# The last image's share of a variance taken from squared projections, and a shorter chain of small steps before the second stage

## The chip, the cores and the metric

The kernel runs on one core of a Trainium2 chip. Times are device microseconds (us) of one execution; lower is better. A core has five engines that run their own instruction streams and meet at semaphores: TensorE (PE, matrix products; PEld is its weight load), VectorE (DVE), ScalarE (ACT), GpSimd (POOL), and SyncE (SP), which here issues every DMA. PSUM is the memory that TensorE writes, in 8 banks of 512 f32 for each of 128 partitions.

## The reference, cut to what matters

Two layers on x of shape 32 x 256 x 32 x 32. Layer 0 is a non-local block: three 1x1 projections of each image, a softmax over 1024 x 1024 scores, the weighted sum `y` (128 channels), a projection `wy` of `y` back to 256 channels, a batch norm of `wy` over all images, and the residual. Layer 1 binarizes that, convolves 3x3 with binarized weights, batch norm again, residual.

```python
y = jnp.einsum('bnm,bmc->bnc', f_div_C, g_x)
y = y.transpose(0, 2, 1)
wy = conv1x1(y, Ww, bw)
mean = jnp.mean(wy, axis=(0, 2), keepdims=True)
var = jnp.mean(jnp.square(wy - mean), axis=(0, 2), keepdims=True)
wy_bn = (wy - mean) * jax.lax.rsqrt(var + EPS)
wy_bn = wy_bn * gamma[None, :, None] + beta[None, :, None]
z = wy_bn.reshape(b, c, h, w) + x
```

The batch norm needs the mean and the variance of `wy` over all 32 images before the first value of `z` can be made.

## The kernel before, in words

There are three stages. Phase A (`phase_a`, turns b = -2 to 32, eight steps t in each) makes `y` of every image: scores on TensorE (L1011), their minimum (L706) and the exponent (ACT, L545), the normalized rows split into a high and a low 16-bit part (ACT L521, DVE L710), a DMA transpose of each 128 rows (`pT`, SP, L360), and the weighted sum on TensorE (`y_part`, L937 to L939). A helper `three` makes each product of split operands as three matmuls, lines 937 to 939, so these lines stand for several products and are told apart by their operands. An image's `y` comes in four quarters q of 256 columns: ACT copies a quarter out of PSUM (`y32`, L530), DVE takes its batch statistics (L716, one record of six numbers for each quarter) and its high half (L720), POOL its low half (L474), and SP stores the image to a scratch tensor (L369). Stage B1 (`turn_b1`) reads `y` back, projects it (`wy_again`, 12 matmuls), applies scale and residual on DVE (`z_part`, L855), takes the sign on ACT (L598), packs it (`make_words`, L828), makes four planes of sums (L835 to L842), and convolves half of the output channels (`conv`, 24 matmuls, L1097). DVE sums the result (`add_outer`, L810). Stage B2 convolves the other half and writes the output.

The variance of `wy` is not taken from `wy` itself in phase A. For each image SP transposes `y` (`transpose_y`, L350) and TensorE forms the gram of it, `y` times `y` transposed (`y_gram`, L983, eight matmuls, into bank 7, `M[1]`); DVE adds it up (`add_gram`, L680). In turn b the image b-2 is so treated. The last two images come at the end: image 30 in turn 32 and image 31 after the loop, since its transpose waits for the last quarter.

After the loop a sequence of short dependent steps turns this into the scale `a0` and shift `c0` of the batch norm. DVE reduces the 128 records of statistics to the mean of `y` (`bn_aggr`, L749). TensorE sums the convolution's weights (48 matmuls of one column, L1064), from which DVE makes the biases `m_bias` of the planes (L754 to L759). TensorE projects the mean (L1069, f32). The gram of image 31 comes (L983, L680); DVE joins the two halves of the gram (`second`, L781); TensorE multiplies it by the weights (L1073, f32); DVE multiplies by the weights once more (`w_t`, L784); TensorE sums over channels (L1076, f32). From there DVE runs a fold of operations on 128 x 2 numbers (L787 to L803), each waiting for the one before by a semaphore (`chain`), with one square root on ACT (L558). Then the first `z_part` (L855) runs.

The orders are written out by hand in each engine's stream, and each engine keeps its own order: an instruction that waits holds all that stand behind it on its engine, and a DMA that waits on SP holds the DMAs behind it. Image 0 is projected for stage B1 (`wy_again(0)`) inside turn 32 of phase A, ahead of the last quarter's weighted sum. `fold` and `kfold` are small scratch tiles; `f(i)` is column i of the fold.

Of the kernel before, what the change touches and what calls it, by code (L numbers as in the profile page):

```python
# [45 lines left out]
P = 128  # L46
# [70 lines left out]
def build(nc, x, wgT, wthT, wphT, wwT, bg, bth, bph, bw, gamma0, beta0, w_cin, w_cout, gamma1, beta1, out):  # L117
    with ExitStack() as ctx:
# [79 lines left out]
        def x_part(par, a, c, cols):  # L198
# [38 lines left out]
        M = [psum[:, 6, :], psum[:, 7, :]]  # L237
        K_SUM = psum[:, 5, 0:KT * PLANES].rearrange("p (h a) -> p h a", a=PLANES)
# [18 lines left out]
            sem("mean_ready"), sem("second_ready"), sem("product_done"), sem("w_t_ready"), sem("moments_done"))  # L257
        dve_step, sqrt_ready, var_ready = sem("dve_step"), sem("sqrt_ready"), sem("var_ready")
# [68 lines left out]
        def _(eng):  # L327
# [19 lines left out]
            def transpose_y(b, par):  # L347
                wait_alone(eng, yl_ready, NQ * (b + 1))
                wait_alone(eng, gram_added, b + 1)
                eng.dma_start_transpose(yT[:, :, :], y16[:, par].rearrange("p a n -> p (a n)")).then_inc(yT_ready, 16)  # L350

            def turn(b, par, _):
                for t in range(NT):
# [9 lines left out]
                    if t == 0 and in_batch(b - 2):  # L363
                        transpose_y(b - 2, par)
                    if isinstance(b, int) and (b, t) == (B, 6):
                        transpose_y(B - 1, 1 - par)
                    if t == 6 and in_batch(b - 1):
                        wait_alone(eng, yl_ready, NQ * b)
                        eng.dma_start(y_dram[b - 1], y16[:, 1 - par]).then_inc(y_stored, 16)  # L369
                    if t == 2 and in_batch(b + 3, 2):  # L370
# [75 lines left out]
        def _(eng):  # L446
# [6 lines left out]
            def turn(b, par, _):  # L453
                for t in range(NT):
# [15 lines left out]
                    if t - 1 in Y_EVAC and in_batch(b + Y_EVAC[t - 1][0]):  # L470
                        db, q = Y_EVAC[t - 1]
                        yp, cols = (par + db) % 2, slice(q * QW, (q + 1) * QW)
# [6 lines left out]
            eng.wait_ge(gram_added, B + 1)  # L479
# [9 lines left out]
        def _(eng):  # L489

            eng.wait_ge(warm_ready, 1)
            eng.activation(warm[:, 1:2], warm[:, 0:1], ACT.Exp)

            def turn(b, par, n):
                for t in range(NT):
# [27 lines left out]
                    if t in Y_EVAC and in_batch(b + Y_EVAC[t][0]):  # L523
                        db, q = Y_EVAC[t]
                        count = NQ * (b + db) + q
                        if isinstance(b, int) and b == 0:
# [4 lines left out]
                                       scale=Y_F).then_inc(y32_ready, 1)  # L531
                    if t in X_SPLIT and in_batch(b + 2 + X_SPLIT[t][0]):
# [23 lines left out]

            eng.wait_ge(var_ready, 1)
# [3 lines left out]
            eng.wait_ge(m_bias_ready, 1)  # L561

            def copy_first(half, i, banks):

                wait_count(eng, partial_ready[half], i)
# [68 lines left out]
        def _(eng):  # L634
# [47 lines left out]

            def turn(b, par, _):
                for t in range(NT):
# [23 lines left out]
                    if in_batch(bt):  # L708
# [3 lines left out]
                                                 op1=ALU.subtract).then_inc(plo_ready, 1)  # L712
                    if t - 1 in Y_EVAC and in_batch(b + Y_EVAC[t - 1][0]):
                        db, q = Y_EVAC[t - 1]
                        eng.wait_ge(y32_ready, NQ * (b + db) + q + 1)
                        eng.bn_stats(stats_y[:, NQ * (b + db) + q], y32[:, q % 2])  # L716
                        if q == 0:
                            wait_count(eng, yT_ready, 16 * (b - 1))
                            wait_count(eng, y_stored, 16 * (b - 1))
                        eng.tensor_copy(y16[:, (par + db) % 2, 0, q * QW:(q + 1) * QW], y32[:, q % 2]).then_inc(yh_ready, 1)  # L720
                    if t == (6 if isinstance(b, int) and b == B else 7) and in_batch(b - 2):
# [29 lines left out]
            chain(eng.tensor_scalar(f(6), ch0[:, 1], 2.0, None, ALU.mult))  # L751
            kf = lambda i: kfold[:, :, i]
            eng.wait_ge(k_done, 1)
            chain(eng.tensor_scalar(kfold[:, :, 0:PLANES], K_SUM, -M_F / 2, None, ALU.mult))  # L754
# [392 lines left out]
```

## Time and profile before

| | us |
|---|---|
| median of three runs (lowest to highest) | 1502.41 (1499.96 to 1504.44) |
| the profiled execution, its own time | 1499.28 |
| span of its trace, first to last instruction | 1497.5 |
| mean granted clock, share of full speed | 0.974 |

| engine | busy us | share of the span |
|---|---|---|
| PE | 1383.0 | 92% |
| DVE | 1324.6 | 88% |
| ACT | 1187.4 | 79% |
| POOL | 439.2 | 29% |

The profiled execution ran 1.8 us longer than its trace spans. Phase A ends near 996 us, stage B1 begins near 1010 us, and B2 near 1270 us. The shares are means over stages with different limits; the short steps between phase A and stage B1 are under 1% of the span and show in the page's overview only as a dip in PE's granted clock. They have to be read in the chain of waits and in the timelines of that stretch.

### The profile page before, as it was taken

Reading aid. Unit: us, or ns where it says so; the run is one execution under the profiler, and the core shown is the slowest. Engines: PE = TensorE matmul, PEld = TensorE weight load, DVE = VectorE, ACT = ScalarE, POOL = GpSimd, SP = SyncE. Lnnn points to the kernel's source line nnn. Section 1 sums busy time; section 2 is a strip of 40 time slices with the busy share of each in tenths; the row PEclk is TensorE's granted clock in tenths of the full one; section 3 lists DMA queues with packets and bytes.
Section 4 is the critical chain, followed back from the end, with each engine's and each line's share of the span. In section 5 each row is a group of like instructions: output and inputs, shape, how many; then the busy total and the mean of one; then the engine's idle time right before and its main releaser. Section 6 shows DMA issues by size and latency. Waiting matters only on the chain.

```text
span 1497.5 us, 30697 instructions
## 1 busy us (share of the span) xinstructions
PE 1383.0 (92%) x9148; PEld 823.6 (55%) x9148; DVE 1324.6 (88%) x2202; ACT 1187.4 (79%) x1740; POOL 439.2 (29%) x395
## 2 busy tenths in 40 slices
PE   5999999999999999999999999969999999999920
PEld 2666666666666666666666665544444444444410
DVE  5888899889988998899889999868888888999976
ACT  5888888888888888888888877736777776888866
POOL 4444345434543454345434544210000000000000
PEclk9999999999999999999999999989999999999965
DMA  6988888888888888898888899968999997677789
GB/s 202 192 205 204 210 217 210 205 212 213 210 203 210 217 210 205 209 217 208 204 206 222 208 229 213 228 156 302 332 331 319 333 332 295 220 255 260 260 314 387
DMA packets 656453, 358.08 MB, mean 239 GB/s; under 512 B 605600, under 2 KB 606496, under 8 KB 656160
## 3 DMA queue, kind: packets, MB, share of 16 engines
q1 hardware_dynamic: 656416, 357.63, 87.3%
q8 instruction: 18, 0.29, 0.1%
q14 instruction: 19, 0.16, 0.0%
HBM read 122.69 MB, written 83.89 MB: 138 GB/s over the span
## 4 chain that ended last, share of the span: by engine, by line
PE 84%; DVE 7%; DMA 3%; issue 3%; ACT 2%; POOL 0%; SPq 0%; DVEq 0%; ACTq 0%
PE psum L1097 22%; PE psum L1011 20%; PE psum L937 14%; PE psum L939 13%; PE psum L938 13%; DMA out<-zb 2%; PE psum L983 2%; DVE p L710 1%; DVE p L706 1%; DMA pT<-p 1%; ACT zb L620 1%; DVE zb L928 1%; ACT p L521 0%; ACT raw L598 0%; DVE zb L855 0%
## 5 line engine op out<-in xcount | busy, mean ns | idle before, releaser
L706 DVE TENSOR_SCALAR_CACHE_REDUCE p<-psum 128x1024 f32<-128x1024 f32 x256 | 312.5, 1221 | 78.2 <-PE psum L1011 78.0
L1011 PE MATMUL psum<-tp 128*128 128x512 f16 x1536 | 373.3, 379 | 4.1 <-POOL tp L460 4.1
L710 DVE SCALAR_TENSOR_TENSOR p<-p,rden 128x1024 bf16<-128x1024 f32 x256 | 362.6, 1416 | 4.3 <-ACT p L521 3.8
L545 ACT ACTIVATE p<-psum,shift 128x1024 f32<-128x1024 f32 x256 | 285.0, 1113 | 87.3 <-DVE p L706 86.7
L521 ACT ACTIVATE p<-p,rden 128x1024 f16<-128x1024 f32 x256 | 293.9, 1148 | 71.1 <-DVE rden L689 69.8
L937 PE MATMUL psum<-pT,g 128*128 128x256 f16 x1024 | 279.0, 272 | 22.6 <-issue 21.0
L939 PE MATMUL psum<-pT,g 128*128 128x256 f16 x1024 | 279.0, 273 | 0.0
L938 PE MATMUL psum<-pT,g 128*128 128x256 bf16 x1024 | 279.0, 272 | 0.0
L1011 PEld LDWEIGHTS psum<-tp 128*128 128x128 f16 x1536 | 147.5, 98 | 162.7 <-POOL tp L460 4.3
L474 POOL TENSOR_TENSOR y<-y 128x256 f16<-128x256 f32 x128 | 97.5, 762 | 449.4 <-DVE y L720 449.4
L468 POOL TENSOR_TENSOR x<-x 128x512 bf16<-128x512 f32 x126 | 194.3, 1542 | 23.5 <-ACT x L541 23.5
L1097 PE MATMUL psum<-v_outer,wu 128*128 128x512 fp8e4 x768 | 176.1, 379 | 3.4 <-issue 2.3
L1097 PE MATMUL psum<-v_inner,wu 128*128 128x512 fp8e4 x768 | 176.4, 379 | 0.0
L460 POOL TENSOR_TENSOR tp<-t,tp 128x512 f16<-128x512 f32 x128 | 148.3, 1159 | 86.1 <-DVE tp L701 86.1
L937 PEld LDWEIGHTS psum<-pT,g 128*128 128x128 f16 x1024 | 100.0, 98 | 76.1 <-issue 43.0
L1097 PEld LDWEIGHTS psum<-v_outer,wu 128*128 128x128 fp8e4 x768 | 73.0, 97 | 100.5 <-issue 15.0
L1097 PEld LDWEIGHTS psum<-v_inner,wu 128*128 128x128 fp8e4 x768 | 75.2, 98 | 91.1 <-issue 0.5
L598 ACT ACTIVATE raw<-zb,c 128x512 int8<-128x512 f32 x128 | 88.5, 775 | 41.9 <-DVE zb L855 41.9
L938 PEld LDWEIGHTS psum<-pT,g 128*128 128x128 f16 x1024 | 100.1, 98 | 33.5
L937 PE MATMUL psum<-x,wproj 128*128 128x512 f16 x256 | 97.7, 382 | 11.7 <-DVE ww L653 10.1
L939 PEld LDWEIGHTS psum<-pT,g 128*128 128x128 f16 x1024 | 100.1, 98 | 11.6
L938 PE MATMUL psum<-x,wproj 128*128 128x512 bf16 x256 | 97.5, 381 | 0.0
(133 smaller groups left out, 2271.6 us busy)
## 6 DMA issues: line engine op xcount, KB each, us to landing
xb<-x SPq DMA_DIRECT2D x32, 1024.0 KB, 8.2
z_scratch<-zb SPq DMA_DIRECT2D x32, 1024.0 KB, 10.1
out<-zb SPq DMA_DIRECT2D x64, 512.0 KB, 3.0
x<-x SPq DMA_DIRECT2D x31, 1024.0 KB, 5.9
xb<-z_scratch SPq DMA_DIRECT2D x44, 512.0 KB, 4.8
y_scratch<-y SPq DMA_DIRECT2D x32, 512.0 KB, 2.9
yb<-y_scratch SPq DMA_DIRECT2D x32, 512.0 KB, 5.3
words<-z_scratch SPq DMA_DIRECT2D x17, 512.0 KB, 5.5
```

What stands on the lines that cost most here:

```text
L460: eng.tensor_tensor(tp16[:, 1 - par, j // 2, 1, cols], t32[:, j % 2], tp16[:, 1 - par, j // 2, 0, cols], ALU.subtract).then_inc(tpl_ready, 1)
L468: eng.tensor_tensor(x_part(xp, 1, c // 2, cols), x32[:, xp, c // 2, cols], x_part(xp, 0, c // 2, cols), ALU.subtract).then_inc(xl_ready, 1)
L474: eng.tensor_tensor(y16[:, yp, 1, cols], y32[:, q % 2], y16[:, yp, 0, cols], ALU.subtract).then_inc(yl_ready, 1)
L521: eng.activation(p16[:, nt % RING, 0], p32[:, nt % 2], ACT.Copy, scale=rden[:, nt % 2:nt % 2 + 1]).then_inc(phi_ready, 1)
L545: eng.activation(p32[:, t % 2], S[t % 2].rearrange("p a n -> p (a n)"), ACT.Exp, bias=shift[:, t % 2:t % 2 + 1], scale=SCORE_F, accum_out= ...
L706: eng.tensor_scalar(p32[:, t % 2], S[t % 2].rearrange("p a n -> p (a n)"), -SCORE_F, None, ALU.mult, ALU.min, accum_out=shift[:, t % 2:t % ...
L710: eng.scalar_tensor_tensor(p16_lo[:, nt % RING], p32[:, nt % 2], rden[:, nt % 2:nt % 2 + 1], p16[:, nt % RING, 0], op0=ALU.mult, op1=ALU.s ...
L937: eng.matmul(dst, stat(0), mov(0), start=first, stop=False)
L938: eng.matmul(dst, stat(0), mov(1), start=False, stop=False)
L939: return eng.matmul(dst, stat(1), mov(0), start=False, stop=last)
L1011: last = eng.matmul(S[t % 2][:, h], tp16[:, par, 0, stat, rows], tp16[:, par, 1, mov, h * HALF:(h + 1) * HALF], start=(stat == 0 and mov = ...
L1097: last = eng.matmul(banks[a], wu[:, c, dy, a, half * P:(half + 1) * P], moving(slot, a, dy, c), start=(c == 0 and dy == 0), stop=(c == KT ...
```

## The change

For image 31 no transpose and no gram are made. Instead its `y` is projected right away as in `wy_again`, one quarter at a time (`wy_last`, 2 x 3 matmuls of 256 columns each, into banks 6, 3, 2 and 6), and ACT squares each quarter from PSUM with an accumulated sum (`square_last`, two ACTIVATEs with accumulator each). The first three quarters come inside turn 32, the fourth after the loop. The sums of the squares join the variance in the fold. The low half of the last quarter is made on DVE and not on POOL. The gram of image 30 is transposed earlier (SP, at the end of turn 31, ahead of the last two `pT`) and multiplied earlier on TensorE, in turn 32. DVE's order in turn 32 is written out anew (`turn_after_last`).

The mean of `y` is a sum of the means in the records (`tensor_reduce` over every third number) in place of `bn_aggr`. `second`, the f32 product and `w_t` stand ahead of the last quarter's statistics or beside them. The fold has fewer operations behind the root, and `c0` is made between the first `z_part`s. `wy_again(0)` moves from turn 32 to behind the moments. The sums of the convolution's weights move behind `a0`, and the biases made from them into turns 0 and 1 of stage B1. The table of the square root is loaded in turn 32 by a dummy activation.

```diff
@@ SP
             def transpose_y(b, par):
                 wait_alone(eng, yl_ready, NQ * (b + 1))
-                wait_alone(eng, gram_added, b + 1)
+                if isinstance(b, int) and b == B - 2:
+                    eng.wait_ge(gram_done, b)
+                else:
+                    wait_alone(eng, gram_added, b + 1)
...
-                    if isinstance(b, int) and (b, t) == (B, 6):
-                        transpose_y(B - 1, 1 - par)
                     if t == 6 and in_batch(b - 1):
...
                         eng.dma_start(y_dram[b - 1], y16[:, 1 - par]).then_inc(y_stored, 16)
+                        if isinstance(b, int) and b == B - 1:
+                            transpose_y(B - 2, 1 - par)
@@ POOL
-            eng.wait_ge(gram_added, B + 1)
+            eng.wait_ge(a0_ready, 1)
@@ ACT
+            def square_last(q):
+                eng.wait_ge(last_wy_done, q + 1)
+                for o in range(KT):
+                    eng.activation(last_junk[:, KT * q + o], LAST_WY[q][:, o], ACT.Square,
+                                   accum_out=last_sums[:, o, q:q + 1]).then_inc(last_squared, 1)
...
+                        if isinstance(b, int) and (b, q) == (B, 2):
+                            eng.activation(warm[:, 1:2], warm[:, 0:1], ACT.Sqrt)
+                            for early in range(3):
+                                square_last(early)
...
+            square_last(NQ - 1)
             eng.wait_ge(var_ready, 1)
@@ DVE
+            def turn_after_last():
+                last, slot, k = B - 1, (NT - 1) % 2, NT * B
+                eng.wait_ge(exp_done, k)
+                eng.reciprocal(rden[:, slot:slot + 1], den[:, slot:slot + 1]).then_inc(recip_ready, 1)
+                y_stats(last, 0)
+                y_high(last, 1, 0)
+                add_gram(B - 3)
+                eng.wait_ge(phi_ready, k)
+                eng.scalar_tensor_tensor(p16_lo[:, (NT - 1) % RING], p32[:, slot], rden[:, slot:slot + 1],
+                                         p16[:, (NT - 1) % RING, 0], op0=ALU.mult, op1=ALU.subtract).then_inc(plo_ready, 1)
+                for q in (1, 2):
+                    y_stats(last, q)
+                    y_high(last, 1, q)
+                add_gram(B - 2)
+                eng.wait_ge(gram_added, B)
+                eng.scalar_tensor_tensor(second, gram[:, 1], 2.0, gram[:, 0], op0=ALU.mult,
+                                         op1=ALU.add).then_inc(second_ready, 1)
+                q = NQ - 1
+                eng.wait_ge(y32_ready, NQ * B)
+                y_high(last, 1, q)
+                eng.wait_ge(yh_ready, NQ * B)
+                eng.tensor_tensor(y16[:, 1, 1, q * QW:], y32[:, q % 2], y16[:, 1, 0, q * QW:],
+                                  ALU.subtract).then_inc(last_yl_ready, 1)
+                chain(y_stats(last, q))
...
+            y_means = stats_y[:, :, :].rearrange("p a s -> p (a s)")[:, 1::3]
             eng.wait_ge(yh_ready, NQ * B)
-            eng.bn_aggr(mean_y[:, :], stats_y[:, :, :].rearrange("p a s -> p (a s)")).then_inc(mean_ready, 1)
+            eng.tensor_reduce(mean_y[:, 0:1], y_means, AX.X, ALU.add).then_inc(mean_ready, 1)
+            eng.wait_ge(product_done, 1)
+            eng.tensor_tensor(w_t, M[1][:, 0:C], wwst[:, :], ALU.mult).then_inc(w_t_ready, 1)
...
-            chain(eng.scalar_tensor_tensor(f(9), YB[0][:, 0:KT], 1.0 / (B * N * Y_S * Y_S), f(8), op0=ALU.mult,
+            chain(eng.scalar_tensor_tensor(f(5), YB[0][:, 0:KT], 1.0 / (B * N * Y_S * Y_S), f(8), op0=ALU.mult,
                                            op1=ALU.subtract))
+            eng.wait_ge(last_squared, KT * NQ)
+            chain(eng.tensor_reduce(f(4), last_sums, AX.X, ALU.add))
+            chain(eng.scalar_tensor_tensor(f(9), f(4), WY_F * WY_F / (B * N), f(5), op0=ALU.mult, op1=ALU.add))
             chain(eng.tensor_scalar(f(0), f(9), 0.0, EPS, ALU.max, ALU.add))
...
             root(mean_steps)
-            half_rstd(f)
-            chain(eng.tensor_tensor(f(5), f(3), f(6), ALU.mult))
-            chain(eng.tensor_scalar(a0[:, :], f(5), WY_F, None, ALU.mult))
-            chain(eng.tensor_tensor(f(9), f(8), f(5), ALU.mult))
-            eng.tensor_tensor(c0[:, :], f(9), ch0[:, 2], ALU.add).then_inc(norm0_ready, 1)
+            chain(eng.tensor_tensor(f(2), f(1), f(1), ALU.mult))
+            chain(eng.tensor_tensor(f(3), f(2), f(0), ALU.add))
+            chain(eng.reciprocal(f(4), f(3)))
+            chain(eng.tensor_tensor(f(5), f(4), f(1), ALU.mult))
+            eng.tensor_tensor(a0[:, :], f(5), f(6), ALU.mult).then_inc(a0_ready, 1)
+            eng.wait_ge(a0_ready, 1)
...
                     for i in range(4):
                         z_part(i)
+                        if isinstance(b, int) and (b, i) == (0, 0):
+                            scale_shift_of_z()
+                        if isinstance(b, int) and (b, i) == (0, 1):
+                            shift_of_z()
+                    if isinstance(b, int) and b == 0:
+                        sums_of_weights()
+                    if isinstance(b, int) and b == 1:
+                        biases_of_planes()
@@ PE
+            def wy_last(q):
+                if q == NQ - 1:
+                    eng.wait_ge(last_yl_ready, 1)
+                    eng.wait_ge(last_squared, KT)
+                else:
+                    eng.wait_ge(yl_ready, NQ * (B - 1) + q + 1)
+                cols = slice(q * QW, (q + 1) * QW)
+                for o in range(KT):
+                    last = three(LAST_WY[q][:, o], lambda a: ww16[:, a, o * P:(o + 1) * P],
+                                 lambda a: y16[:, 1, a, cols], True, True)
+                last.then_inc(last_wy_done, 1)
...
                     if isinstance(b, int) and (b, t) == (B, 2):
+                        y_gram(B - 2, B)
                         eng.wait_ge(exp_done, NT * B)
-                        wy_again(0, 0, 0)
-                    if isinstance(b, int) and (b, t) == (B, 4):
-                        y_gram(B - 2, B)
+                        for early in range(3):
+                            wy_last(early)
...
             phase_a(eng, turn)
+            eng.wait_ge(second_ready, 1)
+            eng.matmul(M[1][:, 0:C], second, wwst[:, :], start=True, stop=True).then_inc(product_done, 1)
+            wy_last(NQ - 1)
+            eng.wait_ge(mean_ready, 1)
...
+            wy_again(0, 0, 0)
             eng.wait_ge(wu_ready, 4)
             eng.wait_ge(border_ready, 2)
-            eng.wait_ge(y32_ready, NQ * B)
+            eng.wait_ge(a0_ready, 1)
```

The matmuls of the mean and of the moments (L1069 and L1076 of before) are kept, between `wait_ge(mean_ready, 1)` and `wy_again(0, 0, 0)`; `y_gram(B - 1, B + 1)` and the old places of the product and the moments are gone.

## Rows read from the trace of the kernel before

**Rows 1.** Chain of waits between phase A and stage B1: start us, us, what.

```profile
993.49 0.27 PE psum L937
997.76 3.54 DVE mean_y L749
1001.35 1.01 PE psum L1069 x4
1002.36 1.74 PE psum L983 x8
1006.67 1.03 PE psum L1076 x4
1007.79 0.17 DVE fold L790
1010.18 1.42 DVE zb L855 x2
1027.89 2.76 PE psum L1097 x12
```

**Rows 2.** Busy time by stretch: engines in us, PEclk, DMA share, GB/s.

```profile
1000.00:1001.00 1.00, 0.00 (x0) 0.00 (x0) 1.00 (x1) 0.00 (x0) 0.00 (x0) 0.50 1.05 231
...
1016.00:1017.00 1.00, 1.00 (x5) 0.37 (x4) 1.00 (x2) 0.00 (x0) 0.00 (x0) 0.76 1.05 356
...
1030.00:1038.00 8.00, 8.00 (x39) 3.63 (x37) 7.65 (x13) 6.38 (x11) 0.00 (x0) 1.00 0.93 321
```

**Rows 3.** Timeline of ACT at the end of phase A; idle before in brackets.

```profile
996.31 0.47 ACT L530 ACTIVATE y<-psum,y_shift 128x256 f32<-128x256 f32 x1 [6.48 <-PE psum L939]
996.80 1.28 ACT L558 ACT_TABLE_LOAD   x1
```

**Rows 4.** Timeline of DVE, from the end of phase A into stage B1.

```profile
988.29 1.28 DVE L710 SCALAR_TENSOR_TENSOR p<-p,rden 128x1024 bf16<-128x1024 f32 x1 [1.22 <-ACT p L521]
...
996.81 0.43 DVE L716 BATCH_NORM_STATS2 stats_y<-y 128x6 f32<-128x256 f32 x1 [5.81 <-ACT y L530]
997.16 0.27 DVE L720 CAST y<-y 128x256 f16<-128x256 f32 x1
997.35 0.41 DVE L680 TENSOR_TENSOR gram<-gram,psum 128x256 f32<-128x256 f32 x1
...
1007.98 0.17 DVE L792 TENSOR_SCALAR fold<-fold 128x2 f32<-128x2 f32 x1
1008.30 0.16 DVE L795 TENSOR_TENSOR fold<-fold,ch 128x2 f32<-128x2 f32 x1
...
1014.55 0.44 DVE L828 TENSOR_SCALAR words<-raw 128x1088 uint16<-128x1088 uint16 x1 [1.64 <-ACT raw L598]
```

**Rows 5.** Timeline of PE in the same stretch.

```profile
989.16 0.38 PE L937 MATMUL psum<-yb,ww 128*128 128x512 f16 x1
...
991.53 0.38 PE L939 MATMUL psum<-yb,ww 128*128 128x512 f16 x1
...
996.98 1.34 PE L1064 MATMUL psum<-tens,wu 128*128 128x1 fp8e4 x48
...
1011.08 0.58 PE L937 MATMUL psum<-yb,ww 128*128 128x512 f16 x1 [3.40 <-DVE zb L855]
...
1016.15 2.92 PE L1097 MATMUL psum<-v_inner,wu 128*128 128x512 fp8e4 x12
```

**Rows 6.** Timeline of SP, the issues of its DMAs.

```profile
965.54 1.72 SPq L350 DMA_TRANSPOSE yT<-y  x1
...
984.89 0.57 SPq L369 DMA_DIRECT2D y_scratch<-y  x1
...
986.17 5.00 SPq L360 DMA_TRANSPOSE pT<-p  x2
```

**Rows 7.** DMA issues of 940 to 1030 us: count, median us to landing.

```profile
pT<-p SPq DMA_TRANSPOSE x15, 4.0
```

**Rows 8.** Groups of ACT's instructions: count, busy us, mean ns, idle before.

```profile
L545 ACT ACTIVATION_READ_ACCUMULATOR p<-psum,shift 128x1 f32 x256 | 49.6, 194 | 0.0
```

More of the change, by code:

```diff
@@ L237, in build @@
         M = [psum[:, 6, :], psum[:, 7, :]]
+        LAST_WY = [psum[:, bank, :].rearrange("p (o n) -> p o n", o=KT) for bank in (6, 3, 2, 6)]
+        Y_MEAN = psum[:, 5, KT * PLANES:KT * PLANES + KT]
+        last_sums = fold[:, 1, :, 0:NQ]
+        last_junk = x32[:, 0].rearrange("p k n -> p (k n)").rearrange("p (i n) -> p i n", n=QW)
         K_SUM = psum[:, 5, 0:KT * PLANES].rearrange("p (h a) -> p h a", a=PLANES)
@@ L559, in _ @@
             eng.wait_ge(norm0_ready, 1)
-            eng.wait_ge(m_bias_ready, 1)
             def copy_first(half, i, banks):
+                if isinstance(i, int) and (half, i) == (0, 0):
+                    eng.wait_ge(m_bias_ready, 1)
                 wait_count(eng, partial_ready[half], i)
@@ L990, in wy_again @@
                 for i in range(4):
+                    if isinstance(b, int) and (b, i) == (0, 2):
+                        eng.wait_ge(last_squared, KT * 3)
                     o, h = i // 2, i % 2
@@ L1055, in _ @@
             phase_a(eng, turn)
+            eng.wait_ge(second_ready, 1)
+            eng.matmul(M[1][:, 0:C], second, wwst[:, :], start=True, stop=True).then_inc(product_done, 1)
+            wy_last(NQ - 1)
+            eng.wait_ge(mean_ready, 1)
+            for o in range(KT):
+                last = eng.matmul(Y_MEAN[:, o:o + 1], wwst[:, o * P:(o + 1) * P], mean_y[:, 0:1], start=True, stop=True)
+            last.then_inc(moments_done, 1)
+            eng.wait_ge(w_t_ready, 1)
+            for o in range(KT):
+                last = eng.matmul(YB[0][:, o:o + 1], p32[:, 0, o * P:(o + 1) * P], ones[:, :], start=True, stop=True)
+            last.then_inc(moments_done, 1)
+            wy_again(0, 0, 0)
             eng.wait_ge(wu_ready, 4)
             eng.wait_ge(border_ready, 2)
-            eng.wait_ge(y32_ready, NQ * B)
+            eng.wait_ge(a0_ready, 1)
             for half in range(KT):
@@ L1066, in _ @@
             last.then_inc(k_done, 1)
-            eng.wait_ge(mean_ready, 1)
-            for o in range(KT):
-                last = eng.matmul(M[0][:, o:o + 1], wwst[:, o * P:(o + 1) * P], mean_y[:, 0:1], start=True, stop=True)
-            last.then_inc(moments_done, 1)
-            y_gram(B - 1, B + 1)
-            eng.wait_ge(second_ready, 1)
-            eng.matmul(M[1][:, 0:C], second, wwst[:, :], start=True, stop=True).then_inc(product_done, 1)
-            eng.wait_ge(w_t_ready, 1)
-            for o in range(KT):
-                last = eng.matmul(YB[0][:, o:o + 1], p32[:, 0, o * P:(o + 1) * P], ones[:, :], start=True, stop=True)
-            last.then_inc(moments_done, 1)
             def moving(slot, a, dy, c):
```

70 lines of the change are left out of this document (45 added, 25 removed).

## The prediction, made before the changed kernel was run

> **What bounds the kernel now.** I read the page's overview first, then the chain of waits, then each engine's timeline over the few microseconds that the change touches. In stage B1 the matmul engine is the bound: in a typical 8 us stretch PE is busy 8.00 of 8.00 [rows 2]. In phase A the chain alternates between PE, DVE and ACT, and nothing in it is edited before its last turn. Between the two lies a stretch in which no engine is full. There the chain runs through one short step after another [rows 1]: the last weighted sum from 993.49, the copy of the last quarter at 996.31 [rows 3], the aggregate of 3.54 us at 997.76, the projected mean at 1001.35, the last gram at 1002.36, the moments at 1006.67, the fold from 1007.79, and the first `z_part` at 1010.18. From there the chain goes through DVE and ACT for two turns of B1 to the convolution at 1027.89, and after that stays on PE. So what the stretch from 996.31 to 1010.18 loses, 13.87 us now, passes to the end as long as PE is waiting at 1027.89, and every later microsecond is PE's and unchanged.
>
> **The change part by part.** I lay the new chain from the same start, 996.31, when ACT copies the last quarter.
>
> Copy: DVE begins 0.50 later, at 996.81, as now [rows 4].
>
> High half: one cast of 0.27, now ahead of the statistics and waited for in full: 997.10. Low half on DVE: a two-operand pass over 256 columns. The nearest rows are the gram's addition, 0.41, and the cast, 0.27 [rows 4]; I take 0.41, the two-operand one: 997.51. Statistics, 0.43: 997.94.
>
> Mean over the records: 128 x 256 f32 with a stride of three numbers. No row shows this operation. From below stands 0.41 (256 numbers in one pass, the gram's addition), from above 3.54, the aggregate that it replaces [rows 1, 4]. The aggregate reads 768 numbers and does more with each; a plain sum is nearer to the addition. I take 0.41: 998.35. The Trainium skill (SBUF — State Buffer, Specifications) says that a 16-byte line wants at least two hits for full bandwidth and that each step to a new line is penalized; the means lie 12 bytes apart, so many reads have no second hit. If each of them cost double, an estimate by that section is 0.27 more, and the saving below would be 7.2 and not 7.5; no row here has such a read alone.
>
> Mean and moments on PE: now 1.01 (1001.35 to 1002.36) and 1.12 (1006.67 to 1007.79), both while the granted clock was 0.50, the 1.2 GHz level [rows 1, 2]. At the 2.4 GHz level they lie between half of that, 1.06 together, and all of it, 2.13. I take 1.35, nearer to half, as PE has worked up to this point: 999.7 for the start of the fold's variance step. `w_t` on DVE runs beside the mean's matmuls, and the f32 product before them, in the 1.4 us in which PE waits for the last low half; both are at nothing, and with the last gram's addition were 2.6 us in the old chain (1004.1 to 1006.67). The gram itself (1.74) and the K sums' steps on DVE are gone from it.
>
> Squares: 24 matmuls and eight ACTIVATEs with accumulator. A square is priced as the copy of the same form, 0.47, plus the 0.19 of reading an accumulator, less overlap, 0.55 to 0.66 [rows 3, 8]. Six of them and the table load of 1.28 must fit into the 6.48 us that ACT idles before the last copy [rows 3]: 1.28 + 6 x 0.6 = 4.9, so they do. The last two follow `wy_last(3)` (six matmuls of 256 columns at half of 2.59/12, 0.65, begun at 997.5): about 998.35 to 999.6. The sums are read one fold step after 999.7, at 999.9. The cover is 0.3 us thin; beyond it lateness costs one to one.
>
> Fold: steps 0.19 to 0.20 apart, 0.32 at the root (1007.79, 1007.98, 1008.30) [rows 1, 4]. Now 2.39 from variance to first `z_part`. New: three steps of 0.19, the root 0.32, three mean steps, five after the root with the wait for `a0`, eight at 0.20: 2.49. The shorter tail is paid back by the two new sums. First `z_part` at 1002.2.
>
> `c0` now comes between the first parts: a step of 0.16 after part 0, and one with a wait after part 1 before ACT may take signs. I take 0.27 (0.1 to 0.35) as a delay of all that follows.
>
> Turn 32 on PE: `wy_again(0)`, 2.59 from 989.16 [rows 5], goes; the gram of image 30 (half of 1.74) and 18 narrow matmuls (1.95) come in its place. The gram waits for its transpose. PE then stood idle until 993.49, so 2.8 us of work begun at 989.9 still ends before that.
>
> The transpose of image 30 on SP moves ahead of the last two `pT`. Its issue takes 1.72; it stands behind the store at 984.89 + 0.57; so `pT` 6, issued at 986.17 now, goes at about 987.2, and `pT` 7 behind it near 989.7, where now its issue is tied to DVE's low half ending at 989.57 [rows 4, 6]; a `pT` lands 4.0 after issue [rows 7], which is 993.49 in the chain. The new order on DVE takes the reciprocal of the last rows ahead of statistics and gram, so that low half comes some 0.8 earlier and is no longer what is late. I take +0.2; the bounds are -0.8 and, if nothing of the transpose is hidden, +1.7.
>
> What moves behind `a0`: `wy_again(0)`, 2.59 beside a fold of 2.49, its first part needed only at 1002.4; the 48 sums, 1.34 [rows 5], done near 1003.8 while DVE is in its four parts; DVE's steps for the biases, in the 1.64 us in which DVE waits for ACT before `words` [rows 4]. All covered at the 2.4 GHz level. POOL's border memsets and SP's loads start from `a0` or from `wy_again(0)`, both still ahead of their first use.
>
> Sum: 996.31 + 0.50 + 0.29 + 0.41 + 0.43 + 0.41 + 1.35 + 2.49 = 1002.2; with 0.2 of SP and 0.27 of `c0`, 1002.7 against 1010.18: 7.5 us saved. On the profiled execution, 1499.28 (span 1497.5 and 1.8 around it), that gives 1491.8. This execution lies 3.1 under the median of the three, 1502.41; from the median I forecast 1494.9, said as 1495.
>
> **The rivals.**
> The clock falls and work that was hidden shows. PEclk is 0.50 from 1000 on, and `wy_again(1)` took 5.07 at that level (1011.08 to 1016.15) where `wy_again(0)` took 2.59 [rows 2, 5]. In the new order PE has only sparse work from 996 to 999.7. Then mean and moments cost 2.13 (+0.8), `wy_again(0)` ends at 1005.6, the 48 sums at twice 1.34 at 1008.3, and DVE, which waits for them before `words` (due 4.4 us after the first part, near 1007.9), loses 0.4. That saves 6.3 if the clock is back by then. If `wy_again(1)` is slow as well, the convolution starts at 1013.4 and reaches the place of 1027.89 after 36 convolving and 12 projecting matmuls (10.7 us), at 1024.1: 3.8 saved. I say 5.3, 1497.1. The Trainium skill (TensorE: Matmul & The Clock Gate, What's actually happening) has it that the slow level is the default and activity releases it; the trace agrees, with 0.76 at 1016 after the matmuls since 1011 [rows 2, 5]. Against the rival: in the old order PE waited from 998.3, the end of the 48 sums, to 1001.35 for the aggregate, and that wait is gone [rows 1, 5].
> The queue. The transposes serialize and the last `pT` lands 1.7 to 4.0 later: 6.0 to 3.7 saved, 1496.4 to 1498.7. For it: three transposes behind a store, back to back.
> The mean costs as the aggregate: 3.1 more, 4.4 saved, 1498.0.
> The change doesn't do what it says: the end hangs on another resource. DMA is at 0.93 in B1 [rows 2]; if that and not PE set B1's pace, 0 to 3 would remain, 1501. Against: PE has no gap there.
> Slower: the low clock holds through the first convolution. The 48 one-column sums and PE's wait for the first planes keep it low after `wy_again(1)`; 24 matmuls then take 10.1 from 1013.4, ending at 1023.5, where now they end at 1021.5 (1016.15 and 24 at 0.22). That is 2.0 slower, 1504.4. By the same two paces it is slower only if the clock is still low past 1019. Against: in the old trace it was back at 1016, after matmuls that began at 1011 [rows 2, 5].
>
> **How the numbers follow.** The forecast has 0.62, and its own range is 1491.7 to 1498.4 (saving 6 to 8.7 by the bounds above, and 2 us either way for the spread of the three runs). Clock 0.14, queue 0.10, mean 0.05, other bound 0.05, slower 0.04. I set 1491.5 to 1500. What a measurement of this kernel can tell from no change is 0.3%, 4.5 us. Faster by more: nearly all of the forecast, two thirds of the clock, most of the queue, 0.78. Within: 0.18. Slower by more: the slower rival at its worst and noise, 0.04.
>
> **What would show it.** No aggregate of 3.5 us and no second gram after 996; the last weighted sum starting within half a microsecond of 993.5; the reduction near 0.4; the mean's and the moments' matmuls faster than 1.0 each; first `z_part` 6 us after the last copy; PEclk 1.00 through `wy_again(0)`; the convolution of 1027.89 about 7.5 earlier, and B1 and B2 of the same length. A first `z_part` that is early with a convolution that is not would make it wrong, as would a last `pT` past 995.

## The result, and the profile after

The changed kernel took 1495.14 us, the median of eleven runs (1490.85 to 1498.14), beside 1501.22 for eleven runs of the kernel before (1498.1 to 1505.29). The ratio is 0.9952, with a 95% interval of 0.9937 to 0.9967. That is 7.2 us of 1501, between 4.9 and 9.5. The forecast was 1495, from a saving of 7.5.

The profiled execution of the changed kernel took 1497.46, with a span of 1495.7. That is only 1.8 less than the profiled execution before, so the two ends can't be compared directly: phase A lasted longer in this one. The last minimum of the scores, near the end of phase A, is a mark that both have. On DVE's timeline it stands, before and after, at:

```profile
983.72 1.22 DVE L706 TENSOR_SCALAR_CACHE_REDUCE p<-psum 128x1024 f32<-128x1024 f32 x1 [0.88 <-PE psum L1011]
```

```profile
989.72 1.23 DVE L774 TENSOR_SCALAR_CACHE_REDUCE p<-psum 128x1024 f32<-128x1024 f32 x1 [1.12 <-PE psum L1116]
```

From there to the end of the span pass 513.78 us before and 505.98 after, 7.80 less.

The seam between phase A and B1 can be compared step by step. First its chain of waits (start us, us, what), which answers to [rows 1]:

```profile
999.54 0.27 PE psum L1027
...
1002.36 0.48 ACT y L552
1002.87 0.30 DVE y L720
1003.20 0.44 DVE y L744
...
1004.54 0.61 PE psum L1167 x4
1005.15 0.45 PE psum L1171 x4
...
1008.22 0.74 DVE zb L937
...
1009.79 2.76 ACT raw L625 x4
...
1026.02 2.76 PE psum L1203 x12
```

From the copy of the last quarter to the first `z_part` now pass 5.85 us (1002.36 to 1008.21), where 13.87 passed before. The aggregate and the second gram are gone from the chain. From the copy to the convolution's outer planes of image 1 pass 23.66 us (to 1026.02), where it was 31.58 (996.31 to 1027.89). So 7.92 of the 8.02 us arrive on PE.

DVE's timeline of the new steps (the bracket is idle time before, and what ended it), answering to [rows 4]:

```profile
1003.54 0.42 DVE L713 BATCH_NORM_STATS2 stats_y<-y 128x6 f32<-128x256 f32 x1
1003.99 0.50 DVE L816 TENSOR_REDUCE mean_y<-stats_y 128x1 f32<-128x256 f32 x1
...
1005.26 0.16 DVE L839 TENSOR_SCALAR fold<-psum 128x2 f32<-128x2 f32 x1 [0.36 <-PE psum L1167]
...
1005.71 0.16 DVE L842 SCALAR_TENSOR_TENSOR fold<-psum,fold 128x2 f32<-128x2 f32 x1
1005.91 0.16 DVE L845 TENSOR_REDUCE fold<-fold 128x2 f32<-128x8 f32 x1
...
1008.21 0.75 DVE L937 SCALAR_TENSOR_TENSOR zb<-psum,a,xb 128x512 f32<-128x512 f32 x1
1008.88 0.15 DVE L865 TENSOR_TENSOR fold<-fold,a 128x2 f32<-128x2 f32 x1
```

The plain sum over the records' means takes 0.50 on this timeline, where the aggregate takes 3.61 on the timeline of before (3.54 in its chain). The `c0` step at 1008.88 slips in between two `z_parts`.

ACT's timeline, answering to [rows 3], shows the first and the sixth of the squares, the copy, and the end of the eighth:

```profile
997.29 0.38 ACT L513 ACTIVATE x<-psum 128x256 f32<-128x256 f32 x1 [0.27 <-PE psum L1029]
...
999.09 0.41 ACT L513 ACTIVATE x<-psum 128x256 f32<-128x256 f32 x1
...
1002.36 0.47 ACT L552 ACTIVATE y<-psum,y_shift 128x256 f32<-128x256 f32 x1 [2.77 <-PE psum L1029]
...
1005.18 0.20 ACT L513 ACTIVATION_READ_ACCUMULATOR x<-psum 128x1 f32 x1
```

Six squares start 0.36 apart (997.29 to 999.09 in five steps), and ACT then waits 2.77 us for the last quarter, so the squares delay nothing. The last one is read out at 1005.38. The fold adds the eight sums at 1005.91, so 0.53 us of cover are left.

Last, the busy time by stretch, with the same columns as in [rows 2]:

```profile
1000.00:1006.00 6.00, 5.04 (x41) 3.85 (x39) 2.54 (x10) 1.31 (x5) 0.00 (x0) 1.00 0.21 87
...
1007.00:1010.00 3.00, 2.89 (x57) 1.83 (x56) 2.78 (x11) 0.21 (x1) 0.64 (x4) 1.00 0.21 48
...
1036.00:1044.00 8.00, 7.83 (x37) 3.40 (x36) 6.67 (x11) 5.27 (x9) 0.00 (x0) 1.00 0.97 307
```

PEclk is 1.00 through the whole seam, where it was 0.50 at 1000 in the kernel before. In stage B1 PE is still the busiest engine (7.83 of 8.00, where it was 8.00).

### The profile page after: what moved, and what is told of

It reads as the page before. It is cut to its first block, busy times and chain, and to the rows that moved or that the text cites. A ratio compares the mean times of both kernels' runs of the same rounds, so it can differ in the third digit from the quotient of the medians.

```text
span 1495.7 us, 30749 instructions
## 1 busy us (share of the span) xinstructions
PE 1385.9 (93%) x9164; PEld 825.0 (55%) x9164; DVE 1322.7 (88%) x2204; ACT 1190.0 (80%) x1757; POOL 437.8 (29%) x394
## 4 chain that ended last, share of the span: by engine, by line
PE 85%; DVE 6%; DMA 3%; issue 2%; ACT 2%; SPq 0%; POOL 0%; DVEq 0%; ACTq 0%
PE psum L1203 22%; PE psum L1116 20%; PE psum L1027 14%; PE psum L1028 14%; PE psum L1029 14%; DMA out<-zb 2%; PE psum L1073 2%; DVE p L778 1%; DVE p L774 1%; DMA pT<-p 1%; ACT zb L647 1%; DVE zb L1018 1%; ACT p L543 0%; ACT raw L625 0%; DVE zb L937 0%
```

## Experiments

The theory: the gain is that of the seam, and in the old order two waits lay side by side there, one for the aggregate and one for the last transpose with its gram. Both had to go, and with them goes the fall of TensorE's clock that they allowed. The rivals: one of the two alone was the cost; or the queue of SP, or phase A, sets the time. Where a version was executed only once, marks of its trace are compared and not its time, since one kernel's times spread by 7 us.

**The aggregate put back into the changed kernel.** The scale of the mean behind it is set to match.

```diff
-    eng.tensor_reduce(mean_y[:, 0:1], y_means, AX.X, ALU.add)
+    eng.bn_aggr(mean_y[:, :], stats_y[:, :, :].rearrange("p a s -> p (a s)"))
```

> The changed kernel with the aggregate over the records (bn_aggr) put back in place of the plain sum, and nothing else. In the changed kernel the first z_part starts 5.85 us after the copy of the last quarter. Theory (one serial chain, each step costs one to one): the aggregate took 3.5 us and the plain sum 0.50, so the first z_part comes 3.1 later, 8.9 to 9.0 after the copy. Rival (the mean was hidden beside the squares and the last projection, and the gain came from the gram alone): under 6.9. On the clock: if PE's wait for the aggregate is what let it fall in the kernel before, PEclk goes to 0.50 here too, the mean's and moments' matmuls take 2.1 instead of 1.1 and the first z_part comes at 9.9 or later; if it was something else, PEclk stays 1.00.

Measured: from the copy (998.71) to the first `z_part` (1008.50) 9.79 us, 3.94 more than with the plain sum. That lies between the 8.9 to 9.0 expected with the clock held and the 9.9 or later expected with it fallen. PE's timeline shows the wait:

```profile
1004.02 1.01 PE L1167 MATMUL psum<-mean_y,wwst 128*128 128x1 f32 x4 [3.16 <-DVE mean_y L816]
```

The busy time by stretch shows what the wait does to the clock (PEclk is the third number from the right):

```profile
1000.00:1004.00 4.00, 0.83 (x6) 0.51 (x6) 3.97 (x3) 0.84 (x4) 0.00 (x0) 0.72 0.32 131
1004.00:1008.00 4.00, 3.98 (x14) 2.59 (x15) 2.22 (x14) 0.21 (x1) 0.00 (x0) 0.50 0.00 0
```

The aggregate lasts 3.62 and so costs 3.1 us in line. After PE's wait of 3.16 the granted clock is 0.50, the 1.2 GHz level. The mean's matmuls take 1.01 instead of 0.61 and the moments 0.85 instead of 0.45, and that is the other 0.8. This is the forecast's rival of the low clock: it isn't in the changed kernel, and putting the aggregate back brings it. The Trainium skill (TensorE: Matmul & The Clock Gate, What's actually happening) has the slow level as the default that activity lifts. This trace agrees: 0.50 after a wait of 3.16.

**The plain sum alone, in the kernel before.**

```diff
-    eng.bn_aggr(mean_y[:, :], stats_y[:, :, :].rearrange("p a s -> p (a s)"))
+    eng.tensor_reduce(mean_y[:, 0:1], stats_y[:, :, :].rearrange("p a s -> p (a s)")[:, 1::3], AX.X, ALU.add)
```

> The kernel before with the plain sum over the records in place of the aggregate, and nothing else. There the first z_part starts 13.87 us after the copy of the last quarter. Serial pricing of the aggregate by itself: 3.1 less, 10.8. Rival (paired waits: the aggregate ended at 1001.3 and the last image's transpose landed at 1002.2, so whichever of the two is taken away leaves the other): 13.0 to 13.9, with the last gram's matmuls starting 5.8 to 6.0 after the copy as now.

Measured: 13.65 us from copy (995.83) to `z_part` (1009.48), against 13.87, as the rival of paired waits has it. The sum takes 0.48 here, and PE then waits for the transpose instead (its gram starts 5.67 after the copy, a little ahead of the expected 5.8 to 6.0):

```profile
1001.50 1.89 PE L983 MATMUL psum<-yT 128*128 128x256 f16 x8 [3.15 <-DMA yT<-y]
```

**The last image's transpose alone left out, in the kernel before.** Its gram reads the transposed `y` of the image before, so this part of the second moment is that of other data.

```diff
-    if isinstance(b, int) and (b, t) == (B, 6):
-        transpose_y(B - 1, 1 - par)
...
-    eng.wait_ge(yT_ready, 16 * (b + 1))
+    eng.wait_ge(yT_ready, 16 * (B - 1) if isinstance(b, int) and b == B - 1 else 16 * (b + 1))
```

> The kernel before without the DMA transpose of the last image's y; its gram is formed from the transpose of the image before, which lies there already (that part of the second moment is so left out). Paired waits: the aggregate still holds the mean's matmuls and so the gram behind them, first z_part 13.0 to 13.9 after the copy. If the transpose's landing alone was what the chain waited for, the gram starts right after the 48 sums of the weights and the first z_part comes 2 to 3 us earlier, 11 to 12.

Measured: 12.94 us (995.47 to 1008.41), just below the expected 13.0 to 13.9. Now the aggregate holds PE:

```profile
1000.51 0.61 PE L1067 MATMUL psum<-mean_y,wwst 128*128 128x1 f32 x4 [3.03 <-DVE mean_y L747]
```

The mean's matmuls take 0.61 behind this wait of 3.03, where they took 1.01 in the kernel before, behind a wait of 3.03 as well. Here the granted clock falls only behind them (0.77 from 1001 to 1002, then 0.50). So the length of the wait alone does not say which matmuls get the slower clock.

**Both edits together, in the kernel before**, with the same part of the second moment taken from other data.

> The kernel before with both edits of the two runs ahead: the plain sum over the records, and no transpose of the last image's y (its gram is formed from the one that lies there, so that part of the second moment is left out). Alone the sum brought 13.87 to 13.65 us from the copy to the first z_part, and the missing transpose 13.87 to 12.94. Theory (paired waits, and with both gone PE no longer waits and keeps its clock): copy, statistics, cast, sum 1.95, mean 0.6, gram 0.95, addition and joining 0.8, product 0.75, w_t 0.45, moments 0.6, fold 2.4: 8.5 us, between 8.2 and 9.5, PEclk 1.00 to the moments. Rival (the effects add): 12.7.

Measured: 8.57 us, inside the expected 8.2 to 9.5. Its chain of waits:

```profile
1001.90 1.18 PE psum L1062 x48
1003.08 0.51 PE psum L1067 x4
1003.59 0.91 PE psum L981 x8
...
1006.54 0.62 PE psum L1074 x4
...
1009.64 1.42 DVE zb L853 x2
```

Alone, the edits gain 0.2 and 0.9; together they gain 5.3. Each wait stood behind the other. The gram (0.91) and the moments (0.62) now run at the full clock, where they took 1.74 and 1.03 [rows 1]; these two alone are 1.24 of the 5.3. In this run the clock falls later (0.87 from 1009 to 1010, then 0.50), while PE waits 3.39 us for the first `z_part`. In the changed kernel `wy_again(0)` fills that stretch, and PEclk stays at 1.00. The rest, from 8.57 to 5.85, is what this chain still holds between mean and fold and the changed kernel has moved or dropped: the second gram, its addition and the product.

**The transpose of image 30 left out of the changed kernel.** The gram of that image then reads the transposed `y` of the image before it.

```diff
-    if isinstance(b, int) and b == B - 1:
-        transpose_y(B - 2, 1 - par)
```

> The changed kernel without the DMA transpose of image 30's y; its gram is formed from the transpose that lies there already (that part of the second moment is left out). It prices what that transpose, now ahead of the last two pT, costs on the queue. In the kernel before the last weighted sum starts 9.77 us after the start of the last minimum of scores, in the changed one 9.82. If the queue eats what the earlier low half gives, it starts 0.6 to 0.9 earlier here, 8.9 to 9.2; if the queue is not what is late, 9.8 as in the changed kernel.

Measured: from the start of the last minimum of the scores (DVE, 985.27) to the last weighted sum on PE (994.28) 9.01 us. The changed kernel has 9.82 (989.72 to 999.54), the kernel before 9.77 (983.72 to 993.49). Against that trace, the transpose in front of the last two `pT` costs 0.8, and it eats what the earlier low half gives. But this stretch is not fixed: it is 9.77 to 9.83 in five traces with the old order on SP, and 9.70 to 10.65 in seven with the changed kernel's. So the transpose costs between 0.7 and 1.6. The seam itself stays at 5.85.

**The running sum of stage B1's third turn set ahead of its `z_parts`**, in the changed kernel, as PE waits for that sum before the outer planes of image 1 (1.84 us at 1026.02).

```diff
+    first_sum = isinstance(b, int) and b == 2
+    if first_sum:
+        add_outer(0, 0, 0, 4)
...
-    if in_batch(b - 2):
+    if in_batch(b - 2) and not first_sum:
```

> The changed kernel, where in turn 2 of stage B1 the first add_outer stands ahead of that turn's z_parts instead of behind them. In the changed kernel PE waits 1.85 us for that sum at 1026.0, 17.8 after the first z_part. Theory (DVE's order is what is late there, and PE is the bound from then on): PE's outer planes of image 1 start 16.0 after the first z_part, and a mark of the steady state (the planes of image 4) comes 1.5 to 1.9 earlier after the first z_part than in the changed kernel. Rival (the z_parts that now come 1.3 later delay the signs and the planes of image 2): the wait comes back two matmul groups later, and the mark moves by under 0.5.

Measured: the outer planes of image 1 start 15.80 us after the first `z_part` (1005.84 to 1021.64), near the 16.0 expected. But one image further on the gain is gone, as PE's timeline shows:

```profile
1021.64 2.75 PE L1206 MATMUL psum<-v_outer,wu 128*128 128x512 fp8e4 x12
...
1032.34 4.36 PE L1206 MATMUL psum<-v_outer,wu 128*128 128x512 fp8e4 x12 [2.75 <-DVE partial L892]
```

The outer planes of image 3 start 36.20 us after the first `z_part`, against 33.69 in the changed kernel: 2.5 later. The expectation of 1.5 to 1.9 earlier missed. DVE's timeline shows why: the third turn's `z_parts` now start 15.01 after the first `z_part` instead of 13.81, and the next sum 25.15 instead of 23.94, so the place in DVE's order that one turn gains is paid back in the next.

**A shorter chain, with that same reordering.** Of the sum over the means, 254 of 256 go ahead of the last quarter. The product with `ww` also moves ahead of it. Independent steps of the fold stand side by side.

```diff
+    eng.tensor_reduce(mean_y[:, 1:2], y_means[:, 0:2 * (NQ * B - 1)], AX.X, ALU.add)
...
+    eng.scalar_tensor_tensor(mean_y[:, 0:1], end[:, 1:2], mean_y[:, 1:2], end[:, 4:5], op0=ALU.add, op1=ALU.add)
```

> The changed kernel with the chain behind the copy shortened further: the f32 product and w_t ahead of the last quarter, the moments' matmuls while PE waits for the low half, the sum over all records but the last done early, so that one operation of 1 column remains, the projection of the last quarter begun with its high half (its two output halves in two banks), independent steps of the fold issued without waiting for each other, one step less after the root; and the sum ahead of the z_parts as in the run beside it. Serial chain: 0.4 from the last quarter and 0.8 to 1.0 from the fold, first z_part 4.5 to 4.8 after the copy instead of 5.85. Rival (the eight squares or wy_again are what ends last by now): 5.3 or more.

Measured: 5.05 us from copy to `z_part` (1001.78 to 1006.83). That is 0.80 less, not the 1.05 to 1.35 expected. The outer planes of image 3 come 36.66 after the first `z_part`, as late as in the run before, with the same reordering.

**The shorter chain alone, the shorter chain with a later store, and both kernels beside them.** These four ran on one chip. The later store is that of image 30's `y`: it is issued behind the last `pT` instead of ahead of that image's transpose.

```diff
+    if not (isinstance(b, int) and b == B - 1):
         eng.dma_start(y_dram[b - 1], y16[:, 1 - par]).then_inc(y_stored, 16)
...
+    if isinstance(b, int) and (b, t) == (B, 1):
+        eng.dma_start(y_dram[B - 2], y16[:, par]).then_inc(y_stored, 16)
```

> The changed kernel with the shortened chain alone (the partial sum of the records' means and the matmul with ww's transpose ahead of the last quarter, one small instruction closing the mean, independent products of the fold side by side), the running sum of the second turn left in its old place. If the chain is what the convolution waits for: from the copy of the last quarter to the first z 5.0 to 5.2 us instead of 5.85, from the first z to the outer planes of image 1 17.8 as in the changed kernel, and the whole 0.6 to 1.0 us below the changed kernel run beside it (ratio to the kernel before 0.9947 instead of 0.9952). Rival, that DVE's order in the first turns of B1 sets the place of the planes and takes the gain back: the mark of the planes moves by under 0.3 us.

> As the run above, and the store of image 30's y to memory is issued behind the last transpose of p instead of ahead of image 30's transpose of y. If the queue of SP is what eats the earlier low half: from the last minimum of the scores to the start of the last weighted sum 9.2 to 9.4 us instead of 9.8 (the store's 0.57 us of issue and its bytes gone from the path), and 0.4 to 0.9 us below the run above in time. Rival, that TensorE waits for the transposed y of image 30 whatever the store does: 9.7 to 9.9 and no difference.

> The changed kernel unaltered, on the same chip as the two runs above, as their measure. Theory: 6 to 9 us below the kernel before in paired rounds (ratio 0.994 to 0.996). Rival, that part of the difference came with the chip or with chance in the phase ahead of the change: a ratio over 0.997.

> The kernel before, unaltered, profiled once more. It tells whether the fall of TensorE's clock near 905 us belongs to the changed kernel. Theory, that it is chance common to both: TensorE's wait near 905 lies between 2.2 and 3.9 us here as well, and where it is over about 2.7 the granted clock of the 20 us around it is below 1.00. Rival, that the change brings it: the clock stays at 1.00 there, as in the first profile of this kernel. In both cases copy to first z is 13.7 to 14.0.

Measured, the times: 1495.81 (1493.45 to 1498.77) with the shorter chain; 1493.47 (1490.0 to 1494.7) with the later store as well; 1492.33 (1491.08 to 1497.07) for the changed kernel unaltered. The kernel before took 1505.42 (1502.13 to 1507.52). The ratios to the kernel before are 0.9937 [0.9922, 0.9953], 0.9916 [0.9901, 0.9931] and 0.9913 [0.9898, 0.9927].

The shorter chain: 5.06 us from copy to `z_part`, as expected. But the planes then come 18.16 after the first `z_part` instead of 17.81, so 0.45 of the 0.80 arrives, and the median is 3.5 above the changed kernel's, not the expected 0.6 to 1.0 below. Between the two traces phase A hides the gain: from the last minimum to the end of the span the shorter chain takes 505.80 and the changed kernel 506.58, but its last minimum came 1.08 later (989.80 and 988.72). Where the medians part no trace shows.

The later store, SP's timeline:

```profile
989.53 1.74 SPq L359 DMA_TRANSPOSE yT<-y  x1
991.36 3.85 SPq L369 DMA_TRANSPOSE pT<-p  x2
995.26 0.68 SPq L385 DMA_DIRECT2D y_scratch<-y  x1
```

The same in the changed kernel beside it:

```profile
989.68 0.57 SPq L380 DMA_DIRECT2D y_scratch<-y  x1
990.35 2.68 SPq L359 DMA_TRANSPOSE yT<-y  x1
993.12 4.07 SPq L369 DMA_TRANSPOSE pT<-p  x2
```

Behind the store, the transpose's issue takes 2.68 instead of 1.74, and the last two `pT` go out 1.8 later. From the last minimum to the last weighted sum pass 8.94 us with the later store (988.70 to 997.64), and 10.27 in the changed kernel (988.72 to 998.99): more than the 0.4 to 0.6 expected. Here the last weighted sum waits for no `pT` any more: PE goes into it straight from the f32 product, so PE's own work is the next bound. The span is 2.4 shorter (1492.9 to 1495.3), yet the medians lie the other way by 1.1, with ranges that overlap. So none of these versions is shown to beat the changed kernel.

The last two traces make the pair that the first two did not, since phase A is about equally long in both (last minima at 989.42 and 988.72). The chain of the kernel before, run again:

```profile
1002.02 0.48 ACT y L530
...
1003.48 3.54 DVE mean_y L749
1007.07 0.95 PE psum L1069 x4
...
1015.83 1.42 DVE zb L855 x2
...
1033.53 2.55 PE psum L1097 x11
```

And of the changed kernel beside it:

```profile
1001.80 0.48 ACT y L552
...
1003.99 0.61 PE psum L1167 x4
...
1007.67 0.74 DVE zb L937
...
1025.47 2.76 PE psum L1203 x12
```

The copies lie 0.22 apart, the first `z_parts` 8.2, the outer planes of image 1 8.06 and the ends of the spans 7.6 (1502.9 and 1495.3). So 0.5 us is given back in the 469 us after the seam. From the last minimum to the end pass 513.48 us before and 506.58 after: 6.90 less, where the first pair gave 7.80.

**Phase A.** In the first profiled pair the last minimum of phase A came at 983.72 before and at 989.72 after. Near 905 PE waits for a `pT`, behind the loads of the output weights on SP's queue. To see whether the change brings this, the four loads were spread over steps 1, 4 and 7 of turn 28 and step 3 of turn 29, where they stood in steps 4 to 7 of turn 28:

```diff
+    late_weights = [(B - 4, 1), (B - 4, 4), (B - 4, 7), (B - 3, 3)]
...
-    if isinstance(b, int) and b == B - 4 and t >= 4:
-        k, cols = (t - 4) // 2, wcols((t - 4) % 2, 2)
+    if isinstance(b, int) and (b, t) in late_weights:
+        part = late_weights.index((b, t))
+        k, cols = part // 2, wcols(part % 2, 2)
```

> The changed kernel with the four loads of the second convolution weights, now issued at steps 4 to 7 of turn 28, spread over steps 1, 4, 7 of turn 28 and 3 of turn 29. In the traces of the changed kernel and its two variants PE waits 3.4, 2.7 and 3.1 us for the pT behind these loads and PEclk falls to 0.50 for some microseconds; in the traces of the kernel before and its two variants the wait is 2.4, 2.2, 2.2 and the clock holds; the last minimum of scores starts at 989.7, 985.2, 985.3 against 983.7, 983.2, 982.9. Theory (the loads hold the pT on the queue): the wait falls under 1.5, no fall of the clock near 905, the last minimum at 983 or earlier. Rival (DVE, which makes the convolution's weights in these turns, is late): wait and fall stay.

Measured: the wait is not gone but moved, behind the load that now goes out at 914.02. PE's timeline:

```profile
921.33 0.37 PE L1030 MATMUL psum<-pT,g 128*128 128x256 f16 x1 [3.24 <-issue]
```

The last minimum came at 987.61 and not at 983 or earlier, so this expectation missed. The kernel before, run again, tells more. Its PE timeline and its busy time by stretch:

```profile
908.48 0.37 PE L937 MATMUL psum<-pT,g 128*128 128x256 f16 x1 [3.27 <-issue]
```

```profile
900.00:920.00 20.00, 16.73 (x104) 10.04 (x102) 16.41 (x28) 12.90 (x21) 5.21 (x5) 0.91 1.16 251
```

Here the unchanged kernel has a wait of 3.27, beside 3.38 in the first changed trace, and the clock below 1.00, and its last minimum is at 989.42. So a long phase A comes without the change as well. Whether the change makes it more frequent is not shown: in five traces with the old phase A the last minimum is at 982.9, 983.2, 983.7, 988.4 and 989.4, in nine with the changed one between 985.2 and 989.8. Nor does the wait alone settle the clock: it was 3.20 in the run with the later store, whose PEclk is 1.00 over the same 20 us.

What stays open: the two comparisons differ more than the seam explains. Medians lie 6.1 apart in the first and 13.1 in the last (a ratio of 0.994 to 0.996 was expected there, and 0.9913 came), and the intervals of the two ratios don't touch. On the last chip the changed kernel's timed runs show a granted clock of 0.977 to 0.98 (1491.08 to 1492.87), its profiled one 0.976 (1497.07), and the kernel before 0.970 to 0.975. The traces show phase A about equally long in both there, so the 5 us beyond the seam's 7.6 lie in executions that have no trace.

## Why the prediction was right, and which steps missed

**The number.** That 1495.14 meets 1495 so closely is partly luck. The forecast took 7.5 off a median of three, 1502.41, where eleven runs gave 1501.22; the medians lie 6.1 apart in this comparison and 13.1 in the last. What bears the 7.5 out is the stretch from the last minimum to the end, 7.80 and 6.90 shorter in the two pairs of traces.

**What bounds.** Right: the chain of 13.87 us was the place. PE bounds B1 on both sides of the change, and the seam's gain passes to the end but for 0.5.

**The terms, from the copy on.** The steps as start to start, with the forecast in brackets: copy 0.51 (0.50), high half 0.33 (0.29), low half 0.34 (0.41), statistics 0.45 (0.43), mean sum to PE's start 0.55 (0.41), mean and moments to the variance step 1.17 (1.35), fold 2.50 (2.49). The sum is 5.85 against 5.88. Two terms were mis-sized, by +0.14 and -0.18, and cancel, so the closeness of the sum is luck too:
- The mean sum: the reduction lasts 0.50 where the gram's addition lasts 0.41. The Trainium skill (SBUF — State Buffer, Specifications (TRN2)) penalizes each step to a new 16-byte line, and with every read at double cost 0.68 was estimated from it. The measured 0.50 lies between, nearer to the addition; no run has this sum over adjacent numbers, so what part of the 0.09 is that penalty is not shown.
- Mean and moments: 0.61 and 0.45. The forecast took 1.35 between the half-price 1.06 and the full 2.13; the clock was full. The matmuls alone add to 1.06; counted to the variance step, as the forecast counted, it is 1.17, near the lower bound.

**c0.** Mis-sized: 0.27 forecast. From the first `z_part` to ACT's signs pass 1.58 (1008.21 to 1009.79), where 1.53 passed before (1010.18 to 1011.71), so 0.05. The steps slip in between the `z_parts`, as DVE's row at 1008.88 shows, ahead of the end of the first (1008.21 and 0.75).

**Squares.** 0.36 each instead of 0.55 to 0.66: copy and accumulator read overlap more than assumed. It cost nothing either way. Their sums were expected 0.3 ahead of the fold and came 0.53 ahead.

**SP's queue.** +0.2 forecast; the stretch from last minimum to last weighted sum grew by 0.05 in the first pair and by 0.48 in the second (9.79 to 10.27), and over all seven traces it lies between 0.1 below and 0.9 above the old one. So the term was one size for what varies from execution to execution. The mechanism was named, but its composition was not: the transpose costs 0.7 to 1.6, and with the shorter chain the later store shortened the stretch to 8.94, from 10.50 in one trace with that chain and 9.70 in the other. The forecast priced the store at its 0.57 of issue alone.

**The work put behind `a0`.** Covered, as said: `wy_again(0)` and the K sums end before they are wanted, with PEclk at 1.00. The chain of waits runs through `wy_again(0)`, which ends at 1008.22; but by the code the first `z_part` needs only its first three matmuls, so the fold's last step (1008.01 and 0.16) is what it waits for.

**The rivals.** The low clock did not come, and the run with the aggregate shows what would have brought it: with that wait back, the clock falls during it. The mean at the aggregate's price: 0.50, not 3.5; and had it been so, it would have cost 3.9 and not 3.1, as the clock falls as well. Another bound: no, since 7.6 of 8.06 arrive. Slower: no.

**One step that failed as written.** The last weighted sum was to start within half a microsecond of 993.5. It started at 999.54. The forecast took phase A's length as fixed, and it isn't: its end varies by 6.5 us over the five traces with the old phase A and by 4.6 over the nine with the changed one. The last `pT`, which was not to come past 995, came late with it. Counted from the last minimum, the step holds.

## What to carry to other kernels

Where two waits of like length lie side by side, taking away either one shows almost nothing (0.2 and 0.9 us here), and both together show 5.3; so look in the trace at what becomes late next before judging an edit by itself. The wait of 3.16 us on the matmul engine had a second price here, the slower clock of the small matmuls behind it (0.8 on top of 3.1). Where two profiled executions differ in a stretch that was not edited, compare durations between marks and not places, and profile the old kernel again.

## What the runs showed of the hardware

- A store in front of transposes on the same queue cost more than its 0.57 of issue: with it behind them, the last weighted sum came 8.94 us after the last minimum, where seven traces with it in front have 9.70 to 10.65, and the following transpose's issue took 1.74 instead of 2.68 to 2.89.
- A sum over 256 f32 numbers, 12 bytes apart, took 0.48 to 0.50 us on DVE, and the statistics' aggregate over 768 numbers 3.61 to 3.62.
- A Square of 256 columns with accumulator comes every 0.36 us on ACT, though its two records (0.38 and 0.19) add to 0.57.
- Four f32 matmuls of one column took 0.61 at the full clock and 1.01 at the lower one. Behind a wait of 3.03 both occurred: 1.01 in the kernel before, 0.61 in the run without the last transpose.
